# Conditioned residual layer: reordering the first batches, and loading batch 0 two chunks at a time

### What does this kernel compute?

```python
def reference(x, f, cond, W, fc_bias):      # x [32,512,512], f [32,1,512,16], cond [32,512], W [512,512]
    z1 = jnp.einsum('bfi,bir->bfr', x, f[:, 0]) / 512
    z = jnp.einsum('bfr,bor->bfo', z1, f[:, 0]) / 16
    y = jnp.einsum('bfi,oi->bfo', x, W) + fc_bias + z + cond[:, None, :]
    return x + jax.nn.gelu(y, approximate=False)
```

### What was edited?

It moves `rank_update` of batch 1 from ahead of batch 0's fourth chunk to ahead of its third, and that of batch 2 from ahead of batch 1's third chunk to ahead of its second. On VectorE it splits `pieces` in two, makes batch 1's third and fourth chunk of full weights ahead of their low parts, delays `add_x` of batch 0's first half until batch 2's low weights are done, and makes the low factors of the second group right after batch 2's full weights. Batch 0's x and weights come in two loads each of two chunks (512 KB, rows of 4 KB; before: 256 KB loads, the first weight chunk in two of 128 KB); batch 1's x is issued by ScalarE after batch 0's second chunk; the rest of the factors is loaded ahead of batch 2's stack. There are three warm-up matmuls instead of two. The host lays the weights out for 4 KB rows.

```diff
@@ constants and SyncE
-    WARM_UPS = 2
+    WARM_UPS = 3
...
-            load_first_x(0)
-            sp.dma_start(base_w[:, 0, 0:EDGE], w_t[0][:, 0:EDGE]).then_inc(edge_w_loaded, 16)
-            sp.dma_start(base_w[:, 0, EDGE:FEATURES], w_t[0][:, EDGE:FEATURES]).then_inc(w_loaded[0], 16)
-            for c in range(1, CHUNKS):
-                load_first_x(c)
-                sp.dma_start(base_w[:, c, :], w_t[c]).then_inc(w_loaded[c], 16)
-                if c == 1:
+            for half in range(CHUNKS // HALF):
+                chunks = slice(half * HALF, (half + 1) * HALF)
+                sp.dma_start(x_in[0][:, chunks, :], batch_chunks(x_t, 0, chunks)).then_inc(x_first_loaded[half], 16)
+                sp.dma_start(base_w[:, chunks, :], w_t[:, chunks, :]).then_inc(w_loaded[half], 16)
+                if half == 0:
                     sp.dma_start(f_parts[:, 0, 2, :], factors[:, 0, :]).then_inc(f_loaded[0], 16)
...
             stack_factors(0, 1)
+            sp.dma_start(f_parts[:, 1:GROUPS, 2, :], factors[:, 1:GROUPS, :]).then_inc(f_loaded[1], 16)
+            stack_factors(0, 2)
             load_x(sp, 0, 2)
-            stack_factors(0, 2)
             load_x(sp, 0, 3)
-            sp.dma_start(f_parts[:, 1:GROUPS, 2, :], factors[:, 1:GROUPS, :]).then_inc(f_loaded[1], 16)
...
@@ ScalarE
-            load_x(act, 0, 1)
             for c in range(CHUNKS):
                 high_pieces(0, c)
                 if c == 0:
                     split_factors(0)
+                if c == 1:
+                    load_x(act, 0, 1)
...
@@ VectorE
-            def pieces(b, c):
+            def full_piece(b, c):
...
                 dve.wait_ge(update_ready, n)
-                if b == 0 and c == 0:
-                    dve.wait_ge(edge_w_loaded, 16)
+                if b == 0:
+                    dve.wait_ge(w_loaded[c // HALF], 16)
+                if n == 1:
                     full_weights(one, 0, EDGE, edge_full_w_ready)
...
                 full_weights(one, rest, FEATURES, full_w_ready)
+
+            def low_pieces(b, c):
...
             for c in range(CHUNKS):
-                pieces(0, c)
+                full_piece(0, c)
+                low_pieces(0, c)
...
             def finish_previous(t, j):
 
+                b = UNROLL * t + j
+                if isinstance(b, int) and b == 1:
+
+                    add_x(0, 0, slice(0, HALF))
                 if not is_first(t, j):
                     add_x(*previous_batch(t, j), slice(HALF, CHUNKS))
-                if j == 1 and not (isinstance(t, int) and t == GROUPS - 1):
+                if j == 1 and not (isinstance(t, int) and t in (0, GROUPS - 1)):
                     low_factors(t + 1)
...
                 if piecewise(tn, jn):
-                    for c in range(CHUNKS):
-                        pieces(b + 1, c)
+                    for c in range(HALF):
+                        full_piece(b + 1, c)
+                        low_pieces(b + 1, c)
+                    for c in range(HALF, CHUNKS):
+                        full_piece(b + 1, c)
+                    for c in range(HALF, CHUNKS):
+                        low_pieces(b + 1, c)
                 elif not is_last(t, j):
...
                     full_weights(slice(0, CHUNKS), 0, FEATURES, full_w_ready)
+                    if piecewise(t, j):
+                        low_factors(1)
...
-                add_x(t, j, slice(0, HALF))
+                if not is_first(t, j):
+                    add_x(t, j, slice(0, HALF))
...
@@ TensorE
             for c in range(CHUNKS):
-                if c == CHUNKS - 1:
+                if c == CHUNKS // 2:
                     rank_update(0, 1)
                 piece(0, c)
...
                     for c in range(CHUNKS):
-                        if c == CHUNKS // 2:
+                        if c == 1:
                             rank_update(*next_batch(t, j))
                         piece(b, c)
```

More of the change, by code:

```diff
@@ L28, with cond_residual_kernel @@
 UNROLL = 4
-def cond_residual_kernel(nc, x_t, x_first, w_t, factors, cond, fc_bias, out_t):
+def cond_residual_kernel(nc, x_t, w_t, factors, cond, fc_bias, out_t):
     fp32 = mybir.dt.float32
@@ L92, in cond_residual_kernel @@
         f_first_zeroed = sem("f_first_zeroed")
-        edge_w_loaded = sem("edge_w_loaded")
         edge_full_w_ready = sem("edge_full_w_ready")
@@ L97, in cond_residual_kernel @@
         bias_loaded = sem("bias_loaded")
-        w_loaded = [sem(f"w_loaded{c}") for c in range(CHUNKS)]
-        x_first_loaded = [sem(f"x_first_loaded{c}") for c in range(CHUNKS)]
+        w_loaded = [sem(f"w_loaded{h}") for h in range(CHUNKS // HALF)]
+        x_first_loaded = [sem(f"x_first_loaded{h}") for h in range(CHUNKS // HALF)]
         x_loaded = [sem(f"x_loaded{s}") for s in range(X_SLOTS)]
@@ L188, in stack_factors @@
                                      pair).then_inc(stacked[slot], 16)
-            def load_first_x(c):
-                sp.dma_start(x_in[0][:, c, :], x_first[c]).then_inc(x_first_loaded[c], 16)
             sp.dma_start(f_first[P - RANK:P, :], factors[0:RANK, 0, :]).then_inc(f_first_loaded, 16)
-            load_first_x(0)
-            sp.dma_start(base_w[:, 0, 0:EDGE], w_t[0][:, 0:EDGE]).then_inc(edge_w_loaded, 16)
-            sp.dma_start(base_w[:, 0, EDGE:FEATURES], w_t[0][:, EDGE:FEATURES]).then_inc(w_loaded[0], 16)
-            for c in range(1, CHUNKS):
-                load_first_x(c)
-                sp.dma_start(base_w[:, c, :], w_t[c]).then_inc(w_loaded[c], 16)
-                if c == 1:
+            for half in range(CHUNKS // HALF):
[3 more added lines that the diff above has]
+                if half == 0:
                     sp.dma_start(f_parts[:, 0, 2, :], factors[:, 0, :]).then_inc(f_loaded[0], 16)
@@ L269, in high_pieces @@
                 if b == 0:
-                    act.wait_ge(x_first_loaded[c], 16)
+                    act.wait_ge(x_first_loaded[c // HALF], 16)
                 else:
@@ L351, in pieces @@
                 dve.wait_ge(update_ready, n)
-                if b == 0 and c == 0:
-                    dve.wait_ge(edge_w_loaded, 16)
+                if b == 0:
+                    dve.wait_ge(w_loaded[c // HALF], 16)
+                if n == 1:
                     full_weights(one, 0, EDGE, edge_full_w_ready)
                     rest = EDGE
-                if b == 0:
-                    dve.wait_ge(w_loaded[c], 16)
-                else:
+                if b > 0:
                     dve.wait_ge(w_high_ready, n - CHUNKS)
@@ L362, in pieces @@
                 full_weights(one, rest, FEATURES, full_w_ready)
+            def low_pieces(b, c):
+                n, one = CHUNKS * b + c + 1, slice(c, c + 1)
                 dve.wait_ge(x_high_ready, n)
@@ L595 @@
     x_t = np.ascontiguousarray(x.transpose(0, 2, 1))
-    w_t = np.ascontiguousarray(np.asarray(L0_cond_W).reshape(P, chunks, P, chunks).transpose(3, 2, 1, 0)
-                               .reshape(chunks, P, features))
+    w_t = np.ascontiguousarray(np.asarray(L0_cond_W).reshape(P, chunks, P, chunks).transpose(2, 3, 1, 0)
+                               .reshape(P, chunks, features))
     factors = np.asarray(fside_Bx1x1024x16_0).reshape(batches // UNROLL, UNROLL, P, chunks, rank)
     factors = np.ascontiguousarray(factors.transpose(1, 4, 0, 3, 2).reshape(UNROLL * rank, batches // UNROLL, features))
-    x_first = np.ascontiguousarray(x[0].T.reshape(P, chunks, rows).transpose(1, 0, 2))
     cond = np.ascontiguousarray(np.asarray(cond_1024).reshape(batches, P, chunks).transpose(1, 0, 2))
@@ L605 @@
     nc = bacc.Bacc("TRN2", target_bir_lowering=False, num_devices=1)
-    arrays = {"x_t": x_t, "x_first": x_first, "w_t": w_t, "factors": factors, "cond": cond, "fc_bias": fc_bias}
+    arrays = {"x_t": x_t, "w_t": w_t, "factors": factors, "cond": cond, "fc_bias": fc_bias}
     args = [nc.dram_tensor(name, a.shape, _mybir.dt.from_np(a.dtype), kind="ExternalInput").ap()
```

### What did one profiled run look like?

The page is one execution under the profiler, slowest core; times in us unless marked ns, Lnnn a source line. Parts: engine busy times, 40 slices in busy tenths (PEclk is TensorE's granted clock), DMA queues, the critical chain, the costliest instruction groups (busy, mean ns, idle before and its releaser), DMA issues.

```text
span 384.7 us, 7825 instructions
## 1 busy us (share of the span) xinstructions
PE 375.4 (98%) x3062; PEld 303.1 (79%) x3062; DVE 297.5 (77%) x191; ACT 204.5 (53%) x215; POOL 0.7 (0%) x5
## 2 busy tenths in 40 slices
PE   5999999999999999999999999999999999999995
PEld 2667778888888888888888888888888888888874
DVE  2658996888977878898777888778789787788832
ACT  2455665545566444566545556654465664445531
POOL 0000000000000000000000000000000000000000
PEclk9999999999999999999999999999999999999999
DMA  7793599999677877777787776788877778773222
GB/s 259 221 264 86 183 264 269 275 280 283 208 217 223 261 221 250 227 206 237 222 265 216 250 223 205 219 257 233 248 233 203 233 215 273 218 259 127 111 109 109
DMA packets 27515, 85.22 MB, mean 222 GB/s; under 512 B 6688, under 2 KB 7072, under 8 KB 23536
## 3 DMA queue, kind: packets, MB, share of 16 engines
q1 hardware_dynamic: 27360, 84.01, 71.7%
q10 hardware_dynamic: 144, 1.05, 0.7%
HBM read 35.75 MB, written 33.55 MB: 180 GB/s over the span
## 4 chain that ended last, share of the span: by engine, by line
PE 91%; DVE 3%; DMA 2%; SPq 2%; ACT 1%; issue 1%; DVEq 0%
PE y L447 79%; PE update L529 4%; PE y L431 2%; PE y L435 2%; PE y L439 2%; DMA base_w<-w_t 2%; SPq L187 1%; DVE full_w L337 1%; ACT result L294 1%; DMA f_stack<-f_parts 1%; PE update L511 1%; DVE w_low L333 1%; DVE x_low L333 1%; DVE result L383 0%; DVE f_parts L333 0%
## 5 line engine op out<-in xcount | busy, mean ns | idle before, releaser
L447 PE MATMUL y<-x_high,w_high 64*128 64x512 f32 x928 | 180.7, 386 | 0.0
L447 PE MATMUL y<-x_low,w_high 64*128 64x512 f32 x928 | 180.7, 386 | 0.0
L294 ACT ACTIVATE result<-y,bias 128x512 f32<-128x512 f32 x128 | 81.0, 684 | 152.4 <-PE y L447 144.6
L447 PE MATMUL y<-x_high,w_low 64*128 64x512 f32 x928 | 124.0, 386 | 0.0
L383 DVE TENSOR_TENSOR result<-result,x_in 128x1024 f32<-128x1024 f32 (+1 forms) x65 | 78.3, 1204 | 53.7 <-ACT result L294 53.7
L447 PEld LDWEIGHTS y<-x_low,w_high 64*128 64x128 f32 x928 | 86.9, 184 | 18.3
L447 PEld LDWEIGHTS y<-x_high,w_high 64*128 64x128 f32 x928 | 86.9, 184 | 18.3
L447 PEld LDWEIGHTS y<-x_high,w_low 64*128 64x128 f32 x928 | 86.9, 184 | 18.3
L337 DVE SCALAR_TENSOR_TENSOR full_w<-update,base_w 128x2048 f32<-128x2048 f32 (+2 forms) x39 | 74.3, 1907 | 26.2 <-PE update L529 20.4
L333 DVE TENSOR_TENSOR x_low<-x_in,x_high 128x2048 fp32r<-128x2048 f32 (+1 forms) x38 | 74.0, 1947 | 1.5 <-ACT x_high L273 1.5
L333 DVE TENSOR_TENSOR w_low<-full_w,w_high 128x2048 fp32r<-128x2048 f32 (+1 forms) x38 | 74.0, 1948 | 0.6
(11 more groups left out here) (18 smaller groups left out, 30.0 us busy)
## 6 DMA issues: line engine op xcount, KB each, us to landing
out_t<-result SPq DMA_DIRECT2D x63, 512.0 KB, 3.4
x_in<-x_t SPq DMA_DIRECT2D x30, 1024.0 KB, 6.4
f_stack<-f_parts SPq DMA_DIRECT2D x180, 64.0 KB, 4.1
f_stack<-f_parts SPq DMA_DIRECT2D x120, 32.0 KB, 4.2
x_in<-x_first SPq DMA_DIRECT2D x4, 256.0 KB, 6.0
x_in<-x_t ACTq DMA_DIRECT2D x1, 1024.0 KB, 6.0
f_parts<-factors SPq DMA_DIRECT2D x1, 896.0 KB, 10.4
base_w<-w_t SPq DMA_DIRECT2D x3, 256.0 KB, 6.0
```

The costliest lines, as they stand in the source:

```text
L294: nc.scalar.activation(result[j % SLOTS][:, m, :], y[m][:, :], ACT.Gelu, bias=bias[:, bass.ds(b * CHUNKS + m, 1)]).then_inc(gelu_ready, 1)
L447: return nc.tensor.matmul(y[m][:, :], w[rows, c, m * P:(m + 1) * P], x[rows, c, :], start=first, stop=last)
```

### How long did it take before?

| what | us |
|---|---|
| time, median of 3 runs | 386.0 (384.74 to 387.25) |
| the profiled execution's own time | 386.5 |
| its span, first to last instruction | 384.7 |
| TensorE busy in the span | 375.4 (98%) |
| VectorE busy, ScalarE busy | 297.5 (77%), 204.5 (53%) |
| first matmul on real x and weights starts at | 8.75 |
| stretch 8.75 to 25.60 (batch 0): its length, TensorE busy | 16.85, 16.85 |
| stretch 25.60 to 39.56 (batch 1): its length, TensorE busy | 13.96, 13.35 |
| stretch 63.64 to 74.97 (one batch later on): its length, TensorE busy | 11.33, 11.33 |
| a small copy into the factor stacks (f_stack), issue to landing, median | 4.1 to 4.2 |
| an x load of 1024 KB, issue to landing, median | 6.0 to 6.4 |

### What did the forecast say?

TensorE was taken to bound the kernel, with the change acting only on the first 52 us. Gains of 0.5 + 0.9 + 1.7 + 0.3 = 3.4 us gave 382.6 us, between 380.2 and 385.0.

### Did it help?

The kernel needs nearly the same time, 0.42% less.

The changed kernel takes 384.2 us (median of 11 runs, 383.76 to 384.63); the kernel before, over 11 runs beside it, 385.35 us (384.31 to 387.25). The ratio is 0.9958, with a 95% interval of 0.9942 to 0.9974: faster by 0.4%, about 1.6 us. The profiled execution of the changed kernel took 384.2 us with a span of 382.0 us, against 384.7 us for the span of before.

A forecast was written before the change was run, and what follows sets the result against it.

The forecast's parts named there:

- The passage to batch 1: Batch 1's first four matmuls on TensorE: with the update one chunk earlier, ScalarE finishes before the banks fill; 1.7 us gained.
- The factor stack: Ahead of batch 0's third chunk: TensorE stalls if first weights land about 1.5 us later and stacks 4.2 us after issue; about 388 us.
- The pace of the first matmuls: Batch 0's first matmuls: an earlier start shortens the pause before them, which may bring the fast pace sooner; 0.9 us gained.
- The start: Wait for first weights: batch 1's x leaves the DMA engines, but 1 MB is awaited instead of 384 KB; 0.5 us gained.
- The update of batch 2 and after: Batch 2's earlier update feeds VectorE work that TensorE did not wait for; 0.3 us gained.

### Why was the prediction right in sign and range, and its gain more than twice too large?

**The cause.** The kernel became faster because the weight update of batch 1 stands one chunk earlier in TensorE's order, with the reordering that goes with it: the reordering alone, with the old loads, took 383.2 us, 0.9928 of the time before (0.9904 to 0.9951), 2.8 us by that ratio. In the profiles 1.95 to 2.11 us of this lie behind batch 0's first chunk, 1.29 to 1.41 of them at the passage to batch 1. The rest lies ahead of that point, where two executions of the kernel before differ by 3.06 us, and is not shown to be the reordering's; nor were the single moves of the reordering timed apart. The new loads alone took 386.08 us, 1.0007 of the time before (0.9989 to 1.0025). Together they make 0.9958, 1.6 us where the prediction had 3.4: by the ratios the loads take back about 1.2 us of what the reordering gives. Of this the profiles of the two kernels show 0.54 us behind the first chunk, most of it a wait of 0.45 us for the factor stack.

**The passage to batch 1, 1.7 us forecast.** The forecast was that ScalarE, with the update one chunk earlier, is through with batch 1's weights in time for the gelus. Right in mechanism, too large, and partly lost. From batch 0's second chunk to batch 1's second group of matmuls the old order took 12.11 us and the new order with the old loads 10.82: 1.29 us saved. ScalarE begins the gelus when the first bank fills, but four gelus take 2.7 us, so the fourth matmul of batch 1 still waits for the last of them; the forecast had let that wait vanish altogether. It had also set 2.14 us, a length from the timeline in which neighbours overlap, against 0.91 us from the chain; from start to start the four matmuls took 1.98 us (26.10 to 28.08), so that even a vanished wait was worth 1.50 us and not 1.7. In the changed kernel the stretch is 11.31 us: 0.49 us of the 1.29 go to a wait for the factor stack.

**The factor stack: the step that failed.** The prediction named a stall for the factor stack as the way in which the kernel could become slower, but made it hang on late first weights, and left it out of the sum. It also reckoned with 4.2 us from issue to landing, the median over the whole kernel, where the five copies concerned took 2.3 us. The weights were not late (they landed 0.26 us earlier), and the stall came all the same. Batch 1's x, 1 MB, was taken out of the way of the first loads and put beside the five copies of batch 1's factors into the stack from which TensorE makes the update. Their landing went from a median of 2.3 us (before, and with x moved back to the front) to 5.2 us; with x as changed and only the other factors moved it stayed at 5.1. The update needs these copies one chunk sooner than it used to. So the part of the change that was to speed up the start slowed the transfer on which the other part leans. The Trainium skill (DMA: Bandwidth & Descriptors, section Queues, rings and completion order) says that each DMA engine takes turns between the queues it has work for; the copies' 2.3 and 5.2 us, alone and beside a load from ScalarE's queue, agree.

**The pace of the first matmuls, 0.9 us forecast.** This term is not shown to be the change's. The prediction expected a shorter pause ahead of the first real matmuls and from it a faster pace; the pause was 2.33 us in both profiles, before and changed. Still the first chunk was 1.02 us shorter, close to the forecast, and that is luck as far as the runs show: in the profile of the kernel before that the prediction read, the chunk took 7.22 us, and in another execution of the same kernel 4.58 us, with spans of 384.7 and 381.8. A link between pause and pace is not refuted: over the eight profiles the first chunk took 4.58 us after pauses of 0.79 and 1.92 us, and 6.19 to 7.22 us after pauses of 2.21 to 4.33. In the changed kernel's profile the granted clock shows the slow stretch: 0.78, 0.50 and 0.87 in the stretches 8 to 10, 10 to 12 and 12 to 14 us, then 1.00, after a pause of 2.33 us without matmuls (0.50 of 2.4 GHz is the lower level, 1.2 GHz). In the first of the two profiles of the kernel before, the one with 7.22 us, the clock record reads 1.00 in every stretch up to 382 us although the first matmuls took 0.43 to 0.51 us, so there the matmul times tell it and the record does not. The Trainium skill (TensorE: Matmul & The Clock Gate, section Part 1: The HAM clock gate) says that the number of slow matmuls at a kernel's start changes from run to run; the two executions agree.

The changed kernel gained little in the one profile where its pace was fast. With the pause filled by matmuls on zeros the first chunk fell from 6.20 to 4.58 us, and the wait for the stack rose from 0.45 to 1.69 us. In both profiles the copies, not TensorE, set when batch 0's third chunk begins. This would fit the narrow spread of the changed kernel (383.76 to 384.63 us, against 383.6 to 386.78 before), but does not settle it: the kernels without this wait, with the reordering alone (382.3 to 383.47) and with batch 1's x moved back to the front (385.91 to 387.03), spread about as little. So the profiled pair differed by 2.70 us, 1.02 of it in this chunk, and the medians by less.

**The start, 0.5 us forecast.** The first real matmul came 0.27 us earlier in the profiled pair, at 8.48, but with the old loads it came at 8.33 in another execution of the kernel before and at 8.32 with the reordering alone. So the old loads were not slower: the clearing of batch 1's x only pays for the larger first loads. With 512 KB loads and batch 1's x at the front, real matmuls began at 10.36 and the kernel took 386.49 us.

**The update of batch 2 and after, 0.3 us forecast.** The sum took it for work that TensorE did not wait for. From batch 1's second group to the update of batch 4 the changed kernel is 0.50 us shorter: the wait for batch 4's stack, 0.32 us in the profile before, is gone, since the low factors it needs are made at 31.36 us instead of 41.73. In the profile with the new loads alone this wait was 1.69 us: the last copy into the stack landed 4.14 us after issue instead of 2.75, and the 1.19 us by which batch 1's second group came sooner were lost. So TensorE did wait here; why that copy was slow was not tested.

**Outside the span.** The time less the span has a median of 1.77 to 1.79 us in the kernel before, 1.78 with the reordering alone, and 2.10 in the changed kernel (2.11 with the new loads alone). These 0.3 us, which no row of the trace shows, are a part of what the loads took back; their cause was not tested.

**The base.** The prediction subtracted 3.4 us from the 386.0 of three runs; over 11 runs the kernel before was at 385.35. Its range, 380.2 to 385.0, held 384.2 by its width and not because the sum came out; the likeliest value, 382.6, did not come. A change within 1% was the likelier case (0.56), and it came.

### What carries over to other kernels?

A large load that is moved off one transfer lands beside another: before moving it, list which small transfers will be in flight in its new place, and whether an engine waits for them sooner than it used to. When two changes act at the same point (an earlier consumer and a later load), time each by itself; here one gave 2.8 us and the other took some of it back. If a part alone gives nothing, look whether a later wait grew by what it gained. Before explaining the difference of two profiles, take a second profile of the kernel before: the first chunk of the same program took 7.22 us in one execution and 4.58 us in the next.

### What did the runs show of the hardware that was not expected?

- Five small copies (32 or 64 KB each) landed after a median of 2.3 us with no large load beside them, and of 5.2 us with 1 MB loading from another engine's queue; 896 KB of factors issued behind them on their own queue made no difference (5.2 and 5.1 us).
- The first four real matmuls took 1.17 us in one execution of the kernel before and 2.04 us in another; the granted clock read 1.00 in both there.
- The first two chunks of weights in one load of 512 KB landed 5.66 to 5.78 us after issue with batch 1's x out of the way (four profiles), the first half chunk (128 KB) 5.5 to 5.95 us with it (three profiles): four times the bytes in about the same time. With batch 1's x in front the 512 KB took 7.56 us.
